# A routing front in one merged pass of sixteen steps, with forty identity transposes ahead of it

## The chip, the cores and the metric

One core of a Trainium2 chip runs the kernel. The metric is the device time of one execution in microseconds (us). Five engines matter: TensorE (PE, its weight loads PEld), VectorE (DVE), ScalarE (ACT), GpSimd (POOL), and SyncE (SP), which here only issues DMAs. Each runs its own instructions in order and waits for the others on semaphores.

## What is computed

Sixteen sequences of 256 tokens with 128 features go through four layers, each added to its input after a layer norm: causal attention with 16 heads, a mixture of experts ("f1"), rotary attention with 16 heads, and the same mixture again ("f2"). The change touches the mixture, which is, cut to its core (`x` of the reference's 16 x 256 tokens, normalised):

```python
logits = jnp.einsum('bsd,ed->bse', hidden_states, gate_w)          # 16 experts
scores = jax.nn.softmax(logits, axis=-1).transpose(0, 2, 1)
topk_w, topk_idx = jax.lax.top_k(scores, cap)                      # 32 tokens for each expert and sequence
x_tok = jnp.take_along_axis(hidden_states[:, None, :, :], topk_idx[..., None], axis=2)
h = jax.nn.gelu(x_tok @ Wg, approximate=False) * (x_tok @ Wu)
eo = (h @ Wd) * topk_w[..., None]                                  # scattered back and added
shared = (jax.nn.gelu(hidden_states @ Ws_g) * (hidden_states @ Ws_u)) @ Ws_d
```

## The kernel before

`expert_choice_ffn` (L606) runs a mixture as four stages with a barrier behind each: `share_and_route` (L642), which this text calls the **front**; `gather` (L940); `experts` (L1008); `combine` (L1124). It is called twice, for f1 and f2, so the front runs twice with the same code; in the trace the tiles of both are named `f_s_...`. All sequences stay in on-chip memory as `tokens`, [128 partitions, 32 tiles, 128 features], two tiles for each of the 16 sequences ("batches", b). A product in near-32-bit precision is made of three fast ones: both operands are split in a high part and a low part, and hi x hi, lo x hi and hi x lo are summed.

The front does two things. It computes the shared expert for all tokens, and it routes: logits, softmax, and for every expert the 32 best tokens of each batch. Before, it does them in two passes over the 16 batches, written out as each engine's own list:

- First pass. VectorE takes statistics of pairs of batches (`stats`, L734), POOL turns them into 1/deviation and offset (L691 to L699), ScalarE normalises (`norm`, L705, two ACTIVATEs a batch), TensorE transposes the two tiles of a batch (`turn`, L844) into a bank `Y`, ScalarE copies out the high part (`high`, L712), VectorE the low part (`low_x`, L744), and TensorE forms the logits (`logit`, L851): the tokens are the stationary operand, so 6 products of 16 columns a batch, each with its own load of 128 x 128 weights. The logits of all batches land in bank `L`.
- Second pass, one batch a step. TensorE: `up` (L860), 12 products of 256 columns into `G` and `U`, then `down` of the batch before (L868). A 32-bit product that is not split is two instructions in the trace, so the four of `down` are eight. ScalarE: Gelu of `G`. VectorE: one piece of the routing (`routing`, L807), then `hidden` (L748), then `add` (L755) of the batch before, from `Y` onto `tokens`. The pieces of routing are five of the softmax and then twelve of the search: four rounds of the eight greatest (`greatest`, L794) and, for each of two groups of experts' rows, their places (`find`, L799). The Exp stands behind Gelu number 2 on ScalarE, and TensorE turns the weights in slot 4.

At the end TensorE brings places and weights into slot order (L899), VectorE writes `of_expert` (L836) and `entry` (L840), and the barrier of the stage follows. ScalarE needs a table for Gelu and another for Exp; loading one is an ACT_TABLE_LOAD.

## Time and profile before

| | us |
|---|---|
| median of 3 runs | 1363.15 (1361.47 to 1364.08) |
| the profiled execution, its time | 1368.66 |
| its span, first to last instruction | 1366.9 |
| TensorE busy | 1256.7 (92%) |
| VectorE busy | 946.7 (69%) |
| ScalarE busy | 777.5 (57%) |
| GpSimd busy | 722.1 (53%) |
| mean granted clock of TensorE | 0.953 |

The profile is of one execution. TensorE has two clock levels, 1.2 and 2.4 GHz; the profile gives the granted one as a share of the higher, so 0.50 is 1.2 GHz. Busy time of matrix products counts their whole latency, and they overlap: what a product costs in a row of many is the distance from one start to the next. The time of a stage is read best from a view that cuts the span in stretches, and a wait from the timeline, where a row gives in brackets how long its engine stood idle before it and what ended that.

### The profile page before, as it was taken

To read this page: it belongs to the slowest core of one execution; us is meant where nothing else is said; L and a number is where in the kernel's file an instruction comes from. 1 tells how busy PE (TensorE), PEld (TensorE's weight loads), DVE (VectorE), ACT (ScalarE), POOL (GpSimd) and SP (SyncE) were. 2 spreads that over 40 slices of the span, in tenths; PEclk is the share of its full clock that TensorE was granted. 3 is DMA by queue.
4 is the path that set the end of the run, shared out by engine and by line. 5 is a ranking of instruction groups with operands and counts; after the bars stand their busy time and mean duration, and the time that the engine had idled before them with its cause. 6 is when DMAs were issued, how large, how long until landed. Compare 5 with 4: busy or idle time off the path is not lost. (4 is left out here: it accounts for less than half of the span.)

```text
span 1366.9 us, 37870 instructions
## 1 busy us (share of the span) xinstructions
PE 1256.7 (92%) x13002; PEld 1019.9 (75%) x13002; DVE 946.7 (69%) x3015; ACT 777.5 (57%) x2178; POOL 722.1 (53%) x813
## 2 busy tenths in 40 slices
PE   2999999997989997799999999999999997989996
PEld 1666666666976887687788878888887876976886
DVE  4888888885575457677777777777777764475456
ACT  1888888885435321566666666666666664435320
POOL 4555555543024210687777777777777763115210
PEclk9999999996799998899999999999999997799998
DMA  5000000000001302000000000000000000001202
GB/s 137 7 1 0 0 0 0 0 1 17 1 24 55 91 18 82 0 2 2 1 0 1 0 1 0 1 0 1 0 0 0 0 1 17 1 24 48 88 28 65
DMA packets 31654, 24.57 MB, mean 18 GB/s; under 512 B 3803, under 2 KB 29948, under 8 KB 31548
## 3 DMA queue, kind: packets, MB, share of 16 engines
q1 hardware_dynamic: 29020, 20.16, 5.1%
q10 hardware_dynamic: 2528, 3.15, 0.9%
q8 instruction: 48, 0.79, 0.2%
q14 instruction: 58, 0.48, 0.1%
HBM read 21.00 MB, written 2.29 MB: 17 GB/s over the span
## 5 line engine op out<-in xcount | busy, mean ns | idle before, releaser
L1473 ACT ACTIVATE b_prob<-b_S,b_shift 128x256 f32<-128x256 f32 x512 | 237.3, 481 | 197.7 <-DVE b_shift L1539 197.7
L1276 POOL TENSOR_TENSOR b_prob<-b_prob,b_r_sum 128x512 f32<-128x512 f32 x256 | 261.0, 1041 | 132.2 <-DVE b_r_sum L1546 131.9
L1539 DVE TENSOR_REDUCE b_shift<-b_S 128x2 f32<-128x512 f32 x256 | 158.8, 681 | 68.0 <-PE b_S L1353 67.8
L233 POOL TENSOR_TENSOR a_prob<-a_prob,a_shift 128x256 f32<-128x256 f32 (+1 forms) x128 | 103.3, 828 | 119.1 <-DVE a_shift L510 119.1
L1362 PE MATMUL b_K<-identity,b_prob 128*128 128x128 f32 x1024 | 133.7, 277 | 10.1 <-ACT b_v L1460 4.5
L1362 PEld LDWEIGHTS b_K<-identity,b_prob 128*128 128x128 f32 x1024 | 111.6, 141 | 24.4 <-issue 10.2
L1377 PE MATMUL b_K<-b_prob_t,b_v 128*64 128x256 f32 x1024 | 124.7, 385 | 1.7 <-DVE b_prob_t L1551 1.7
L315 PE MATMUL a_K<-identity,a_prob 128*128 128x128 f32 x768 | 116.2, 278 | 6.8 <-DVE a_o L528 6.8
L1473 ACT ACTIVATION_READ_ACCUMULATOR b_prob<-b_S,b_shift 128x1 f32 x512 | 108.4, 212 | 3.0 <-issue 3.0
L510 DVE CUSTOM_DVE_ANT_0 a_prob<-a_S,a_bias 128x256 f32<-128x256 f32 x256 | 107.5, 420 | 0.0
L1377 PEld LDWEIGHTS b_K<-b_prob_t,b_v 128*64 128x64 f32 x1024 | 68.4, 136 | 50.0 <-issue 20.6
L315 PEld LDWEIGHTS a_K<-identity,a_prob 128*128 128x128 f32 x768 | 85.4, 141 | 20.0 <-DVE a_o L528 13.6
L1551 DVE COPY b_prob_t<-b_K 128x512 f32<-128x512 f32 x128 | 88.1, 688 | 17.3 <-PE b_K L1362 9.9
L1087 DVE TENSOR_TENSOR f_e_hid<-f_e_act_g,f_e_U 128x512 f32<-128x512 f32 x64 | 44.0, 687 | 71.8 <-ACT f_e_act_g L1064 71.8
L936 POOL TENSOR_TENSOR f_w_w_lo<-f_w_w_in,f_w_w_hi 128x512 fp32r<-128x512 f32 x32 | 41.1, 1285 | 94.4 <-ACT f_w_w_hi L932 94.4
L1064 ACT ACTIVATE f_e_act_g<-f_e_G 128x512 f32<-128x512 f32 x64 | 38.3, 598 | 91.6 <-PE f_e_U L1117 91.6
L440 ACT COPY a_prob_t<-a_K 128x384 f32<-128x384 f32 x192 | 85.3, 481 | 8.8 <-PE a_K L315 8.7
L1353 PE MATMUL b_S<-b_rot 32*128 32x256 f32 x1024 | 86.7, 408 | 3.7 <-ACT b_prob L1473 3.0
L1270 POOL TENSOR_TENSOR b_rot<-b_scaled,b_turned 128x512 f32<-128x512 f32 x64 | 81.7, 1277 | 8.4 <-POOL b_turned L1267 6.3
L507 DVE CUSTOM_DVE_ANT_0 a_prob<-a_S,a_bias 128x128 f32<-128x128 f32 x256 | 72.6, 283 | 18.9 <-issue 18.8
L1267 POOL TENSOR_TENSOR b_turned<-b_swapped,b_turn_s 128x512 f32<-128x512 f32 x64 | 82.5, 1289 | 0.8 <-DVE b_swapped L1533 0.7
L1327 PE MATMUL b_K<-b_xt_hi,b_w_hi 128*128 128x256 f32 x252 | 78.1, 310 | 2.6 <-DVE b_xt_lo L1526 2.6
(222 smaller groups left out, 3322.2 us busy)
## 6 DMA issues: line engine op xcount, KB each, us to landing
f_w_w_in<-wg SPq DMA_DIRECT2D x32, 128.0 KB, 2.2
f_w_w_in<-wu SPq DMA_DIRECT2D x32, 128.0 KB, 2.2
f_w_w_down<-wd SPq DMA_DIRECT2D x32, 128.0 KB, 2.1
out<-tokens SPq DMA_DIRECT2D x1, 2048.0 KB, 8.7
a_bias<-a_bias_by_distance SPq DMA_DIRECT2D x32, 32.0 KB
a_bias<-a_bias_by_distance ACTq DMA_DIRECT2D x32, 32.0 KB
b_w_in<-b_wqk SPq DMA_DIRECT2D x1, 768.0 KB, 5.1
b_w_in<-b_wv SPq DMA_DIRECT2D x1, 512.0 KB
```

The costliest lines, as they stand in the source:

```text
L233: last = nc.gpsimd.tensor_tensor(two, two, shift[:, GH * (g % 2):GH * (g % 2) + 2, t:t + 1].broadcast_to([128, 2, cols.stop - cols.start]) ...
L315: last = nc.tensor.transpose(K[i][:, 128 * c:128 * c + 128], prob[g % 2][:, i, 128 * c:128 * c + 128], ident[:, :])
L440: nc.scalar.copy(prob_t[g % 2][i // 2][:, i % 2, :], K[i][:, 0:CAUSAL]).then_inc(s["pta"], 1)
L510: nc.vector.tensor_tensor_reduce(out=prob[g % 2][:, i, 128:CAUSAL], in0=S[i][:, 128:CAUSAL], in1=bias[:, g, i, :], scale=-SCALE, scalar=BI ...
L1267: nc.gpsimd.tensor_tensor(turned[:, :], swapped[g % 2][:, :], turn_s[:, :], ALU.mult).then_inc(s["tu"], 1)
L1276: nc.gpsimd.tensor_tensor(prob[at][:, :, :], prob[at][:, :, :], r, ALU.mult).then_inc(s["scaled"], 1)
L1353: last = nc.tensor.matmul(S[i][:, N * t:N * t + N], of[rows, g, 128 * t:128 * t + 128], of[rows, g, N:W], start=(part == 0), stop=(part == 1))
L1362: last = nc.tensor.transpose(K[i][:, N * kt + 128 * t:N * kt + 128 * t + 128], prob[at][:, t, 128 * kt:128 * kt + 128], ident[:, :])
L1377: last = nc.tensor.matmul(K[0][DH * e:DH * e + DH, N * p:N * p + N], v[par][:, kt, DH * h:DH * h + DH], prob_t[GH * (g % 2) + i][:, kt, :] ...
L1473: last = nc.scalar.activation(prob[at][:, t, :], S[i][:, N * t:N * t + N], ACT.Exp, bias=shift[:, at, t:t + 1], accum_out=total[:, at, t:t ...
L1539: nc.vector.tensor_reduce(shift[:, at, :], S[i][:, :].rearrange("p (t k) -> p t k", t=NH), AX.X, ALU.max, negate=True).then_inc(s["mx"], 1)
L1551: nc.vector.tensor_copy(prob_t[GH * (g % 2) + i][:, :, :], K[i][:, :].rearrange("p (k q) -> p k q", k=NH)).then_inc(s["ptv"], 1)
```

## The change

The front's two passes become one, of steps t = 0 to 15 (and 16 for the last down). The batches are normalised, turned, cast and split in pairs p = 0 to 7; pair t + 1 is turned in step t, behind the ups of batch t. Even pairs are normalised on ScalarE as before, odd pairs on POOL in two passes. Logits are formed for two pairs at once (q = 0 to 3, in steps 1, 3, 5 and 7), the other way round: the gate's weights are stationary, a batch of the four has 32 output rows, and 8 unsplit 32-bit products (the high and the low part of the tokens against the unsplit gate) give the logits transposed; ScalarE copies them, and two products with the identity turn them back (`turn_logits`). `gate_w` is loaded twice side by side to fill 32 columns. Softmax is in steps 8 and 9, the search in steps 10 to 15, two pieces a step. `Y` holds a pair, ScalarE copies it to `shared`, and POOL adds it to `tokens`; POOL also writes `of_expert`, ScalarE `entry`. And ahead of all this, TensorE makes forty transposes of the identity into `G`, which nobody reads.

```diff
     sb = lambda name, shape, dt=F32: ctx.enter_context(nc.sbuf_tensor(tag + name, shape, dt))
     bank = lambda name: ctx.enter_context(nc.psum_tensor(tag + name, [128, 512], F32))
-    C = 2 * F + E
+    LANE = 128 // BQ
+    C, SPLIT = 2 * F + LANE, 2 * F
     TWO, TILES = 2, 2 * NH
     PAIRS = NB // TWO
     ROUNDS = CAP // 8
-    W_SLOT, EXP_SLOT = 4, 2
-    w_in, w_hi, w_lo = sb("w_in", [128, C]), sb("w_hi", [128, C], F32R), sb("w_lo", [128, C], F32R)
+    SOFTMAX, WEIGH, SEARCH = 8, 9, 10
+    w_in, w_hi, w_lo = sb("w_in", [128, C]), sb("w_hi", [128, SPLIT], F32R), sb("w_lo", [128, SPLIT], F32R)
     w_down = sb("w_down", [128, FT, D])
     consts, gate = sb("consts", [128, 3]), sb("gate", [128, 1])
...
-    G, U, Y = ([bank(n + str(u)) for u in range(2)] for n in ("G", "U", "Y"))
-    L, W = bank("L"), bank("W")
+    G, U = ([bank(n + str(u)) for u in range(2)] for n in ("G", "U"))
+    T, LT, L, Y = bank("T"), bank("LT"), bank("L"), bank("Y")
...
+    of_pair = lambda p: slice(TILES * p, TILES * p + TILES)
+
+    def arriving(t):
+
+        return [p for p in (t + 1,) if p < PAIRS]
+
+    def complete(t):
+
+        return [q for q in range(NQ) if 2 * q + 1 in arriving(t - 1)]
...
-        for src, at in ((gate_w, 2 * F), (ws_g, 0), (ws_u, F)):
+        for src, at in ((gate_w, 2 * F), (gate_w, 2 * F + E), (ws_g, 0), (ws_u, F)):
             sp.dma_start(w_in[:, at:at + src.shape[1]], src).then_inc(s["w_loaded"], 16)
+        sp.dma_start(w_down[:, :, :], ws_d.rearrange("(t p) d -> p t d", p=128)).then_inc(s["d_loaded"], 16)
-        sp.dma_start(w_down[:, :, :], ws_d.rearrange("(t p) d -> p t d", p=128)).then_inc(s["d_loaded"], 16)
...
+        def deviations(p):
+            tiles = of_pair(p)
...
+        def norm(p):
+            tiles = of_pair(p)
+            nc.gpsimd.tensor_tensor(xn_all[:, tiles, :], x[:, tiles, :], mv[:, tiles, 0:1].broadcast_to([128, TILES, D]),
+                                    ALU.subtract).then_inc(s["xc"], 1)
+            pool.wait_ge(s["xc"], p // 2 + 1)
+            nc.gpsimd.tensor_tensor(xn_all[:, tiles, :], xn_all[:, tiles, :],
+                                    rstd[:, 1, tiles].rearrange("p (t a) -> p t a", a=1).broadcast_to([128, TILES, D]),
+                                    ALU.mult).then_inc(s["xnp"], 1)
...
+        def add(p):
+            tiles = of_pair(p)
+            pool.wait_ge(s["yc"], p + 1)
+            nc.gpsimd.tensor_tensor(x[:, tiles, :], x[:, tiles, :], shared[p % 2][:, :, :], ALU.add).then_inc(s["xadd"], 1)
+
+        added = 0
+        for p in range(0, PAIRS, 2):
+            deviations(p)
+            deviations(p + 1)
+            norm(p + 1)
+            if p >= 4:
+                add(added)
+                added += 1
         pool.wait_ge(s["o_loaded"], 32)
         nc.gpsimd.tensor_copy(of_batch[:, :, :], lies[:, :].rearrange("p (b a) -> p b a", a=1).broadcast_to([128, BG, 128]))
+        for p in range(added, PAIRS - 1):
+            add(p)
+        for g in range(NG):
+            pool.wait_ge(s["placed"], g + 1)
+            nc.gpsimd.tensor_tensor(of_expert[:, g, :, :],
+                                    token[:, g, :].rearrange("p (a c) -> p a c", a=1).broadcast_to([128, E, CAP]),
+                                    owns[:, :].rearrange("p (e a) -> p e a", a=1).broadcast_to([128, E, CAP]), ALU.mult)
+        add(PAIRS - 1)
...
-
-        def high(b):
-            act.wait_ge(s["xt"], b + 1)
-            nc.scalar.copy(xt_hi[:, b, :], Y[b % 2][:, 0:N]).then_inc(s["xth"], 1)
...
-        for b in range(NB):
-            if b + 1 < NB:
-                norm(b + 1)
-            high(b)
...
+        def high(p):
+            act.wait_ge(s["xt"], p + 1)
+            nc.scalar.copy(xt_hi[:, TWO * p:TWO * p + TWO, :], T[:, :].rearrange("p (b n) -> p b n", b=TWO)).then_inc(s["xth"], 1)
...
+        def copy_logits(q):
+            act.wait_ge(s["lgt"], q + 1)
+            need(act, s["lg"], q)
+            nc.scalar.copy(lt[:, :], LT[:, 0:N]).then_inc(s["ltc"], 1)
+
+        def copy_y(p):
+            act.wait_ge(s["y"], TWO * p + 2)
+            need(act, s["xadd"], p - 1)
+            nc.scalar.copy(shared[p % 2][:, :, :], Y[:, :].rearrange("p (t d) -> p t d", t=TILES)).then_inc(s["yc"], 1)
+
+        norm(0)
+        for p in arriving(0):
+            if p % 2 == 0:
+                norm(p)
+        act.wait_ge(s["w_loaded"], 64)
+        nc.scalar.copy(w_hi[:, :], w_in[:, 0:SPLIT]).then_inc(s["split"], 1)
+        high(0)
+        for t in range(NB + 2):
+            if t >= 3 and t % 2 == 1:
+                copy_y((t - 3) // 2)
+            if t < NB:
+                gelu(t)
+            for p in arriving(t):
+                high(p)
+            for p in arriving(t + 1):
+                if p % 2 == 0:
+                    norm(p)
+            for q in complete(t):
+                copy_logits(q)
+            if t == SOFTMAX:
                 act.wait_ge(s["low"], 1)
                 nc.scalar.activation(low[:, :, :], low[:, :, :], ACT.Exp).then_inc(s["exped"], 1)
+            if t == WEIGH:
+                act.wait_ge(s["turned"], 1)
+                nc.scalar.copy(left[0][:, :, :], T[:, :].rearrange("p (g n) -> p g n", g=NG)).then_inc(s["left0"], 1)
+        act.wait_ge(s["listed"], 1)
+        nc.scalar.copy(entry[:, :, :, :], L[:, 0:2 * NQ * E].rearrange("p (k q e) -> p k q e", k=2, q=NQ))
 
...
-        def low_x(b):
-            dve.wait_ge(s["xth"], b + 1)
-            nc.vector.tensor_tensor(xt_lo[:, b, :], Y[b % 2][:, 0:N], xt_hi[:, b, :].bitcast(F32), ALU.subtract).then_inc(s["xtl"], 1)
+        def low_x(p):
+            dve.wait_ge(s["xth"], p + 1)
+            two = slice(TWO * p, TWO * p + TWO)
+            nc.vector.tensor_tensor(xt_lo[:, two, :], T[:, :].rearrange("p (b n) -> p b n", b=TWO), xt_hi[:, two, :].bitcast(F32),
+                                    ALU.subtract).then_inc(s["xtl"], 1)
...
-        def add(b):
-            dve.wait_ge(s["y"], b + 1)
-            tiles = slice(NH * b, NH * b + NH)
-            nc.vector.tensor_tensor(x[:, tiles, :], x[:, tiles, :], Y[b % 2][:, 0:N].rearrange("p (t d) -> p t d", t=NH),
-                                    ALU.add).then_inc(s["xadd"], 1)
...
+        def shifted():
+            dve.wait_ge(s["lg"], NQ)
+            link(nc.vector.tensor_reduce(top[:, :], logits, AX.X, ALU.max))
+            linked()
+            nc.vector.tensor_tensor(low[:, :, :], logits, over(top[:, :]), ALU.subtract).then_inc(s["low"], 1)
+
+        def weighted():
+            dve.wait_ge(s["exped"], 1)
+            link(nc.vector.tensor_reduce(total[:, 0, :], low[:, :, :], AX.X, ALU.add))
+            linked()
+            link(nc.vector.reciprocal(total[:, 1, :], total[:, 0, :]))
+            linked()
+            for half in range(NH):
+                of_half = lambda ap: ap.rearrange("p (q h j) e -> p h q j e", q=NQ, h=NH)[:, half, :, :, :]
+                nc.vector.tensor_tensor(weight[:, half, :, :].rearrange("p (q j) e -> p q j e", q=NQ), of_half(low[:, :, :]),
+                                        of_half(over(total[:, 1, :])), ALU.mult).then_inc(s["weighed"], 1)
 
         def greatest(r):
+            if r == 0:
+                dve.wait_ge(s["left0"], 1)
             linked()
             for g in range(NG):
                 link(nc.vector.max(best[:, g, 8 * r:8 * r + 8], left[r % 2][:, g, :]))
+            if r + 1 == ROUNDS:
+                linked()
+                nc.vector.memset(gate[:, :], 0.0).then_inc(s["bested"], 1)
...
+            else:
+                linked()
+                nc.vector.tensor_copy(token[:, g, :], pos[:, g, :]).then_inc(s["placed"], 1)
...
-        for p in range(PAIRS):
-            if p + 2 < PAIRS:
-                stats(p + 2)
-            low_x(TWO * p)
-            low_x(TWO * p + 1)
-        for b in range(NB):
-            routing(b)
-            hidden(b)
-            if b > 0:
-                add(b - 1)
-        routing(NB)
-        linked()
-        nc.vector.tensor_copy(token[:, :, :], pos[:, :, :]).then_inc(s["placed"], 1)
-        add(NB - 1)
-        dve.wait_ge(s["placed"], 1)
-        dve.wait_ge(s["o_loaded"], 32)
-        for g in range(NG):
-            nc.vector.tensor_tensor(of_expert[:, g, :, :],
-                                    token[:, g, :].rearrange("p (a c) -> p a c", a=1).broadcast_to([128, E, CAP]),
-                                    owns[:, :].rearrange("p (e a) -> p e a", a=1).broadcast_to([128, E, CAP]), ALU.mult)
-        dve.wait_ge(s["listed"], 1)
-        nc.vector.tensor_copy(entry[:, :, :, :], L[:, 0:2 * NQ * E].rearrange("p (k q e) -> p k q e", k=2, q=NQ))
+        nc.vector.tensor_tensor(w_lo[:, :], w_in[:, 0:SPLIT], w_hi[:, :].bitcast(F32), ALU.subtract).then_inc(s["split"], 1)
+        low_x(0)
+        for t in range(NB):
+            for p in arriving(t + 2):
+                stats(p)
...
-        def turn(b):
-            pe.wait_ge(s["xn"], b + 1)
-            need(pe, s["xtl"], b - 1)
+        def turn(p):
+            pe.wait_ge(s["xnp"] if p % 2 else s["xna"], p // 2 + 1)
+            need(pe, s["xtl"], p)
+            for t in range(TILES):
+                last = nc.tensor.transpose(T[:, 128 * t:128 * t + 128], xn_all[:, TILES * p + t, :], ident[:, :])
+            last.then_inc(s["xt"], 1)
+
+        def logit(q):
+            pe.wait_ge(s["xtl"], 2 * q + 2)
+            need(pe, s["ltc"], q)
+            for k, xt in enumerate((xt_hi, xt_lo)):
+                for j in range(BQ):
+                    last = nc.tensor.matmul(LT[LANE * j:LANE * j + LANE, 0:N], w_in[:, 2 * F:C], xt[:, BQ * q + j, :].bitcast(F32),
+                                            start=(k == 0), stop=(k == 1))
+            last.then_inc(s["lgt"], 1)
+        def turn_logits(q):
+            pe.wait_ge(s["ltc"], q + 1)
+            of_lane = ident[:, :].rearrange("p (j r) -> p j r", r=LANE)[:, :, 0:E]
             for half in range(NH):
-                last = nc.tensor.transpose(Y[b % 2][:, 128 * half:128 * half + 128], xn_all[:, NH * b + half, :], ident[:, :])
-            last.then_inc(s["xt"], 1)
-
-        def logit(b):
-            pe.wait_ge(s["xtl"], b + 1)
-            for half in range(NH):
-                at, rows, cols = E * (NH * b + half), slice(128 * half, 128 * half + 128), slice(2 * F, C)
-                nc.tensor.matmul(L[:, at:at + E], xt_hi[:, b, rows], w_hi[:, cols], start=True, stop=False)
-                nc.tensor.matmul(L[:, at:at + E], xt_lo[:, b, rows], w_hi[:, cols], start=False, stop=False)
-                last = nc.tensor.matmul(L[:, at:at + E], xt_hi[:, b, rows], w_lo[:, cols], start=False, stop=True)
+                at = BQ * E * (NH * q + half)
+                last = nc.tensor.matmul(L[:, at:at + BQ * E], lt[:, 128 * half:128 * half + 128], of_lane, start=True, stop=True)
             last.then_inc(s["lg"], 1)
...
-            need(pe, s["xadd"], b - 1)
+            if b % TWO == 0:
+                need(pe, s["yc"], b // TWO)
...
-        turn(0)
-        pe.wait_ge(s["split"], 2)
-        for b in range(NB):
-            if b + 1 < NB:
-                turn(b + 1)
-            logit(b)
...
+        def turn_weights():
+            pe.wait_ge(s["weighed"], NH)
...
+                    last = nc.tensor.transpose(T[:, N * g + 128 * half:N * g + 128 * half + 128], tiles, ident[:, :])
+            last.then_inc(s["turned"], 1)
...
+            return last
+
+        for n in range(WARM):
+            nc.tensor.transpose(G[n % 2][:, 0:128], ident[:, :], ident[:, :])
+        turn(0)
+        pe.wait_ge(s["split"], 2)
+        for t in range(NB + 1):
+            if t < NB:
+                pe.wait_ge(s["xtl"], t // TWO + 1)
+                need(pe, s["hid"], t - 1)
+                up(t, G[t % 2], 0, "gg")
+                up(t, U[t % 2], F, "uu")
+            for p in arriving(t):
+                turn(p)
+            for q in complete(t):
+                logit(q)
+            if t == 1:
+                pe.wait_ge(s["d_loaded"], 48)
+            if t > 0:
+                down(t - 1)
+            for q in complete(t):
+                turn_logits(q)
+            if t == WEIGH:
+                turn_weights()
+        pe.wait_ge(s["bested"], 1)
+        list_slots(1, best)
+        list_slots(0, token).then_inc(s["listed"], 1)
```

How this moves instructions, at three places. TensorE, start of the front and step 1. Before, the first pass begins with:

```order
L848 MATMUL f_s_Y<-identity,f_xn_all 128x128 x4
L855 MATMUL f_s_L<-f_s_w_hi,f_s_xt_hi 128x16
L856 MATMUL f_s_L<-f_s_w_hi,f_s_xt_lo 128x16
L857 MATMUL f_s_L<-f_s_w_lo,f_s_xt_hi 128x16
L855 MATMUL f_s_L<-f_s_w_hi,f_s_xt_hi 128x16
L856 MATMUL f_s_L<-f_s_w_hi,f_s_xt_lo 128x16
L857 MATMUL f_s_L<-f_s_w_lo,f_s_xt_hi 128x16
L848 MATMUL f_s_Y<-identity,f_xn_all 128x128 x2
```

Now the front begins with:

```order
L966 MATMUL f_s_G<-identity 128x128 x40
L908 MATMUL f_s_T<-identity,f_xn_all 128x128 x4
L931 MATMUL f_s_G<-f_s_xt_hi,f_s_w_hi 128x256
L932 MATMUL f_s_G<-f_s_xt_lo,f_s_w_hi 128x256
L933 MATMUL f_s_G<-f_s_xt_hi,f_s_w_lo 128x256
```

and between the ups of batch 1 and those of batch 2 stand:

```order
L908 MATMUL f_s_T<-identity,f_xn_all 128x128 x4
L916 MATMUL f_s_LT<-f_s_xt_hi,f_s_w_in 32x256 x4
L916 MATMUL f_s_LT<-f_s_xt_lo,f_s_w_in 32x256 x4
L943 MATMUL f_s_Y<-f_s_w_down,f_s_hid 128x128 x4
L925 MATMUL f_s_L<-identity,f_s_lt 128x64 x2
```

The 96 products of 16 columns are gone, and ups stand right behind the first pair's transposes, with later pairs' transposes between them.

ScalarE, from the first normalised pair to step 1 now:

```order
L753 ACTIVATE f_xn_all<-tokens,f_s_offset,f_s_rstd 128x128 x4
L782 CAST f_s_w_hi<-f_s_w_in 128x512
L759 CAST f_s_xt_hi<-f_s_T 128x512
L764 ACT_TABLE_LOAD
L764 ACTIVATE f_s_act_g<-f_s_G 128x512
L759 CAST f_s_xt_hi<-f_s_T 128x512
L753 ACTIVATE f_xn_all<-tokens,f_s_offset,f_s_rstd 128x128 x4
L764 ACTIVATE f_s_act_g<-f_s_G 128x512
```

The normalisation of pair 2 stands behind the cast of pair 1 and ahead of the Gelu of step 1; before, all normalisation was done ahead of the first Gelu.

POOL, the last part of the front now (before, POOL ended it with the CAST of of_batch in the first pass):

```order
L720 TENSOR_TENSOR f_xn_all<-f_xn_all,f_s_rstd 128x512
L727 TENSOR_TENSOR tokens<-tokens,f_s_shared 128x512
L738 CAST f_of_batch<-f_s_lies 128x1024
L727 TENSOR_TENSOR tokens<-tokens,f_s_shared 128x512 x5
L743 TENSOR_TENSOR f_of_expert<-f_s_token,f_s_owns 128x512 x2
L727 TENSOR_TENSOR tokens<-tokens,f_s_shared 128x512
```

The last add stands behind both of_expert, so it is the last thing on POOL.

## Rows read from the trace of the kernel before

**Rows 1.** The page: span, and granted TensorE clock in 40 slices (tenths).
```profile
span 1366.9 us, 37870 instructions
...
PEclk9999999996799998899999999999999997799998
```
**Rows 2.** Busy time by stretch, first front; after the engines: granted clock, DMA share, GB/s.
```profile
321.80:326.40 4.60, 0.00 (x1) 0.00 (x1) 3.19 (x20) 1.47 (x4) 3.02 (x10) 0.50 0.32 83
326.40:353.20 26.80, 26.54 (x128) 25.77 (x128) 13.61 (x70) 18.72 (x47) 10.58 (x27) 0.50 0.03 8
353.20:394.80 41.60, 40.30 (x326) 39.97 (x325) 28.54 (x73) 12.78 (x19) 0.00 (x0) 0.93 0.00 1
394.80:396.90 2.10, 0.95 (x66) 0.67 (x65) 2.02 (x5) 0.00 (x0) 0.00 (x0) 1.00 0.03 8
```
**Rows 3.** Busy time by stretch, second front, 1144.4 to 1219.5 (five stretches, two shown).
```profile
1144.40:1147.40 3.00, 0.00 (x0) 0.00 (x0) 2.38 (x18) 0.00 (x0) 1.54 (x6) 1.00 0.35 99
1147.40:1149.06 1.66, 0.00 (x0) 0.00 (x0) 0.80 (x2) 1.46 (x4) 1.52 (x4) 0.53 0.30 69
...
sum 75.12, PE 67.76 PEld 66.37 DVE 47.37 ACT 32.97 POOL 13.59; mean PE 13.55 PEld 13.27 DVE 9.47 ACT 6.59 POOL 2.72
```
**Rows 4.** Timeline (start, us taken, engine), second pass of the first front.
```profile
367.12 0.46 PEld L893 LDWEIGHTS f_s_W<-identity,f_s_weight 128*128 128x128 f32 x4
...
370.80 0.36 PE L863 MATMUL f_s_G<-f_s_xt_hi,f_s_w_hi 128*128 128x256 f32 x1
...
372.28 1.05 PE L873 MATMUL f_s_Y<-f_s_w_down,f_s_hid 128*128 128x128 f32 x8
...
373.09 0.36 PE L863 MATMUL f_s_G<-f_s_xt_hi,f_s_w_hi 128*128 128x256 f32 x1
```
**Rows 5.** Timeline, head of the first front.
```profile
324.85 0.20 POOL L699 TENSOR_TENSOR f_s_offset<-f_s_offset,f_s_rstd 128x4 f32<-128x4 f32 x1
324.93 0.63 ACT L717 CAST f_s_w_hi<-f_s_w_in 128x528 fp32r<-128x528 f32 x1 [5.90 <-DMA f_s_w_in<-ws_u]
...
325.47 1.65 ACT L708 ACTIVATE f_xn_all<-tokens,f_s_offset,f_s_rstd 128x128 f32<-128x128 f32 x4
325.59 0.71 DVE L818 TENSOR_TENSOR f_s_w_lo<-f_s_w_in,f_s_w_hi 128x528 fp32r<-128x528 f32 x1 [1.25 <-ACT f_s_w_hi L717]
...
326.40 0.69 PE L848 MATMUL f_s_Y<-identity,f_xn_all 128*128 128x128 f32 x2 [6.09 <-ACT f_xn_all L708]
```
**Rows 6.** TensorE alone by stretch, end of the causal attention, and its timeline there.
```profile
311.90:314.90 3.00, 2.88 (x30) 1.00 0.00 0
...
318.00:321.80 3.80, 1.85 (x6) 0.51 0.00 0
...
313.57 1.27 PE L315 MATMUL a_K<-identity,a_prob 128*128 128x128 f32 x9
```
**Rows 7.** The same timeline: products of 32 output rows in four lanes.
```profile
311.90 0.86 PE L309 MATMUL a_K<-a_prob_t,a_v_pad 128*32 128x256 f32 x16 [0.74 <-ACT a_prob_t L440]
```
**Rows 8.** The page's groups: line engine op, out<-in xcount | busy, mean ns | idle before.
```profile
L1276 POOL TENSOR_TENSOR b_prob<-b_prob,b_r_sum 128x512 f32<-128x512 f32 x256 | 261.0, 1041 | 132.2 <-DVE b_r_sum L1546 131.9
...
L936 POOL TENSOR_TENSOR f_w_w_lo<-f_w_w_in,f_w_w_hi 128x512 fp32r<-128x512 f32 x32 | 41.1, 1285 | 94.4 <-ACT f_w_w_hi L932 94.4
```
**Rows 9.** Timeline, softmax in the second pass of the first front.
```profile
363.13 1.28 ACT L726 ACT_TABLE_LOAD   x1
...
364.82 1.16 PE L873 MATMUL f_s_Y<-f_s_w_down,f_s_hid 128*128 128x128 f32 x8 [1.30 <-DVE f_s_hid L752]
```
**Rows 10.** Timeline, search and tail of the first front on VectorE.
```profile
369.39 0.75 DVE L797 MAX8 f_s_best<-f_s_left 128x8 f32<-128x256 f32 x2
...
395.39 1.29 DVE L836 TENSOR_TENSOR f_of_expert<-f_s_token,f_s_owns 128x512 bf16<-128x512 f32 x2
```

96 lines of the change are left out of this document (33 added, 63 removed).

## The prediction

> **What bounds the kernel now.** I read the page first. The span is 1366.9 us and TensorE's granted clock is below full in a few slices only [rows 1]; two of these stretches are the routing front, which runs once in each of the two mixture parts. Then I cut the first front into stretches [rows 2]. The reader is to see four pieces: 4.6 us in which TensorE does nothing, 26.8 us of transposes and logits (TensorE busy 26.54 us, granted clock 0.50, the 1.2 GHz level), 41.6 us of up and down products at 0.93, and 2.1 us of listing. Their sum is 75.1 us. The second front sums to 75.12 us, but there the clock still stands at 1.00 (2.4 GHz) in its first 3.0 us [rows 3]. Both fronts lie wholly on the path: every other engine waits behind them, and a barrier ends each. So what a front gets shorter by, the kernel gets shorter by.
>
> In the 26.8 us TensorE is busy without being of use: in a batch it runs two transposes and six products of 16 columns, each of these as costly as a weight load at half clock. In the 41.6 us the pace is TensorE's: 373.09 less 370.80 is 2.29 us a step [rows 4], of which up has 1.48 (370.80 to 372.28) and down 0.81.
>
> **The change, part by part.** Per front, from the start of the stage.
>
> *Head.* The forty transposes need nothing but the identity, so they start with the stage. The first normalised pair comes later: the first deviation is done at 325.05 (324.85 + 0.20), four ACTIVATEs take 1.65 us [rows 5], so 326.7, or 4.9 us in. At the high clock four transposes load in 0.46 us [rows 4], 0.115 us each; at the low clock a pair takes 0.69 us of which one's own latency is 0.43 [rows 5], so about 0.26 each. Forty cost 4.6 us all high and 10.4 us all low: these are the bounds. The first front enters at 0.50 [rows 6]. If the clock comes after some 3 us (12 at 0.26, 28 at 0.115) the forty end at 6.3 us, 1.4 us after the pair was ready; I take this. Then turn(0) 0.46, its latency 0.2, the 512-column cast 0.63 and subtraction 0.71 [rows 5]: the first up product starts at 8.4 us. The w_hi cast behind norm(0), the fourth load on SyncE's queue and w_lo are all done within the forty (cast at 327.4, w_lo at 328.1); w_down is loaded sooner, nothing waits for it. In the second front the forty run high from the start, the pair is the later one at 4.9 us, and up starts at 6.9 us.
>
> Do transposes alone raise, or hold, the clock? In 311.90 to 314.90 TensorE ran 14 of them beside one group of small products (nine in a row at 313.57), and was granted 1.00 throughout; in the sparser work up to 321.80 it fell to 0.51 [rows 6]. That speaks for their counting. Against it: the pairs of the 26.8 us never raised it [rows 2], though they were thinly sown. In the Trainium skill, "TensorE: Matmul & The Clock Gate", Part 4 (PE-mode transpose), it says that the full clock does not engage for transpose mode, because it does not count as busy in the same way. By that rule the forty would cost 10.4 us and buy nothing; the trace, where the nine-in-a-row stretch keeps 1.00, leans the other way without deciding it. It is rival A.
>
> *Merged steps t = 0 to 7.* TensorE's work at the high clock: eight ups of 1.48 (11.8; twelve products, about 0.12 each), seven turns of 0.46 (3.2), seven downs of 0.81 (5.7) and four times the logits. These are now 8 products of 32 output rows and 256 columns in four lanes, in 32-bit, so 16 instructions. The nearest row is one of the same shape: 16 instructions in 0.86 us, 0.05 each [rows 7]; the other bound is the whole-array 0.12 of an up, 1.9 us. I take 0.88, the row of the same shape, and 0.36 for turning them back (4 instructions): 5.0 for four. Sum 25.7. Waits: turn(2) needs ScalarE's cast of pair 1 (0.63) and the four ACTIVATEs (1.65) after turn(1), 2.45 us with latency, with 1.48 of up in between: 1.0. For turns 4 and 6, 2.3 us lie in between: 0.15 each. A logit copy is twice late by 0.1. So 27.2 us.
>
> POOL is the engine to watch: a pair's deviations take 1.7, twice that and a two-pass normalisation of 2 x 1.04 make 5.5 us for two steps, and 6.8 with an add of 1.29 [rows 8]; TensorE takes 6.7 for two. It keeps up since it begins early. ScalarE has at most 2.9 in a step (gelu 0.6, cast 0.63, norm 1.65), VectorE 2.7.
>
> *Steps 8 and 9.* Step 8 is an ordinary one, 2.3. In step 9 the softmax is in TensorE's way: counted from the end of up(8), hidden(8), maximum and subtraction are done at 2.3, Exp at 2.95 (its table, 1.28 [rows 9], is loaded ahead), the copy of Y 3.6. TensorE has 2.3 of work: down(8) waits 1.3. Then VectorE's weights (0.7 + 0.35 + 0.84) come at 4.85, and TensorE waits 0.45 more, and turns them in 0.46. Step 9 is 4.5 us. Before, the same thing cost 1.3 [rows 9].
>
> *Steps 10 to 15* go at 2.29: 13.7. The adds have left VectorE (16 x 0.42), but it now does two pieces of the search in a step (0.75 for two maxima [rows 10], 0.9 for a find), with hidden 2.3 to 2.5 us: just over TensorE's 2.29, so the last hidden is some 1.3 us late.
>
> *Tail.* From the end of down(14): 1.3 wait, down(15) 0.8, then not this but POOL ends it: two of_expert at about 1.04 each (VectorE took 0.65 each, 1.29 for two [rows 10]) after the last token, and the last add 1.29. 5.5 us.
>
> Sum: 8.4 + 27.2 + 2.3 + 4.5 + 13.7 + 5.5 = 61.6 against 75.1: 13.5 us less. Second front: 1.5 less at the head, 60.1, so 15.0 less. Together 28.5 us. Nearly every hand-over stands in this at nothing, some ten a front on the path; for these I take off 0.5 and forecast a gain of **28 us**. The profiled execution, 1368.7 us, stands 5.5 above the median of the runs, 1363.15; taken from its own time the sum gives 1340.7, and from the median **1335 us**. All else (gather, experts, combine, attention) is as before; but their short clock dips can begin elsewhere, which is worth 3 us either way.
>
> **The rivals.**
> *A: the forty do not lift the clock.* They then cost 10.4 in place of 6.3 (+4.1), turn(0) 0.6 more, and the merged steps begin low. The products stage before ran low for 0.07 x 2 x 41.6 = 5.8 us [rows 2], which costs 2.9: first front +7.6. In the second, the clock falls 3.0 us in [rows 3] with 26 done: 14 x 0.145 = 2.0, less what the pair's readiness hides (0.3), +0.6 +2.9: +5.2. Gain 28 - 12.8: **1348 us**. For: the rule above and the sparse pairs of [rows 2]. Against: the stretch at 1.00 in [rows 6].
> *B: POOL sets the pace.* If its 512-column passes slow to twice (they run beside VectorE's stats and finds), two steps take 3.4 + 4.2 + 2.6 = 10.2 against 6.7 for the last two rounds, 7.5 for the first two, and the tail grows by 3.4: 2 x 3.5 + 2 x 0.8 + 3.4, about 12 a front. Gain 4: **1359 us**. Against: 256 executions average 1.04 beside a VectorE that is busy [rows 8].
> *C: slower: the clock stays at 0.50 through the merged steps,* as it did for 26.8 us of a busy TensorE [rows 2], since waits and 32-row products thin out the ups. At half speed the 44 us of work of steps 0 to 15 cost as much again, less the 2.9 in A's price and some 4 of waits that go: 37 a front, 74 over A, **about 1422 us**. It is slower than before from the point where some 15 us of low clock beyond A's come in each front (7.6 us of A's remaining gain, at half speed). Against: the same ups and downs rose within 5.8 us before, and still make up two thirds of the mix.
> That the change does not do what it says, that the merge does not overlap because one engine's order serialises it, is B with another engine.
>
> **How the numbers follow.** Forecast 0.74, A 0.16, B 0.06, C 0.04. Own range of the forecast: logits at 1.9 instead of 0.88 add 8 in all, the dips 3; all waits gone takes off 6. So 1327 to 1346; holding A too, the range is 1327 to 1350. A measurement tells about 0.2%, 2.7 us, from no change. Faster: forecast, A, and most of B, 0.95; same 0.01; slower 0.04.
>
> **What the profile after would show.** Fronts of 62 and 60 us; TensorE's clock at 1.00 by the first up product; turn(2) waiting about 1 us for ScalarE's xn_all; down(8) for ScalarE's copy of Y; POOL's last add ending the stage. Wrong if: the forty last over 8 us in the first front (A), turns of odd pairs wait for POOL (B), PEclk reads 0.5 in the middle (C), or the logit products take over 1.2 us.

## The result, and the profile after

The changed kernel takes **1341.5 us**, the median of 4 runs (1340.9 to 1347.3), against 1363.0 for the kernel before: ratio 0.9844, 95% interval 0.9818 to 0.9871, a gain of 21.5 us. A second measurement, in the experiments, gave 1339.0 us (6 runs), ratio 0.9825 (0.9800 to 0.9850), a gain of 24.7. The forecast was 1335 and 28.

The profiled execution took 1340.9 us, 0.6 us from its median. Span and granted clock, which answer to [rows 1]; the slices of 6 and 7 where the first front stood and the two of 7 of the second are gone:

```profile
span 1339.1 us, 37956 instructions
...
PEclk9999999998989998899999999999999999989998
```

The first front by stretch, as in [rows 2]. Here the cuts are at the events that the prediction summed: the first up product, the first of steps 8, 9 and 10, the end of down(14), the end of POOL's last add.

```profile
321.95:331.15 9.20, 7.66 (x45) 7.48 (x45) 5.33 (x31) 3.60 (x7) 7.12 (x17) 0.70 0.26 62
331.15:359.70 28.55, 27.76 (x260) 24.40 (x261) 15.78 (x60) 16.41 (x35) 18.64 (x30) 1.00 0.01 2
359.70:362.03 2.33, 2.33 (x23) 2.33 (x22) 0.56 (x1) 1.31 (x2) 0.00 (x0) 1.00 0.00 0
362.03:367.05 5.02, 3.21 (x28) 2.85 (x26) 4.22 (x8) 3.55 (x5) 1.26 (x1) 1.00 0.00 0
367.05:381.00 13.95, 13.95 (x123) 13.95 (x121) 11.92 (x40) 5.94 (x10) 3.85 (x3) 1.00 0.00 1
381.00:385.36 4.36, 2.27 (x75) 1.76 (x73) 1.95 (x7) 0.85 (x2) 3.31 (x3) 1.00 0.01 4
```

The reader is to see the clock column first: 0.70 in the head, 1.00 from the first up product to the end, where [rows 2] had 0.50 for 26.8 us and 0.93 after. Then the PE column: it is full in all rows but the head, the merged steps with the 0.8 us of one wait, step 9 (3.21 of 5.02) and the tail. The front is 63.4 us against 75.1.

The second front (the row answers to [rows 3]; six stretches, first and sum shown) is 61.4 us against 75.1:

```profile
1129.70:1136.90 7.20, 5.21 (x44) 4.79 (x45) 5.22 (x31) 3.65 (x7) 5.45 (x13) 1.00 0.32 80
...
sum 61.43, PE 54.74 PEld 50.09 DVE 39.67 ACT 31.66 POOL 34.12; mean PE 9.12 PEld 8.35 DVE 6.61 ACT 5.28 POOL 5.69
```

So the two fronts gave 11.7 and 13.7, together 25.4 us from profile to profile.

### The profile page after: what moved, and what is told of

Read it like the earlier page. It is cut to its first block and busy times, and to the rows that moved or that the text cites. A ratio compares the mean times of both kernels' runs of the same rounds, so it can differ in the third digit from the quotient of the medians.

```text
span 1339.1 us, 37956 instructions
## 1 busy us (share of the span) xinstructions
PE 1230.1 (92%) x13046; PEld 988.8 (74%) x13050; DVE 931.0 (70%) x2965; ACT 773.6 (58%) x2158; POOL 762.5 (57%) x849
```

## The experiments

To compare profiles of many kernels, the stage is measured here from POOL's first instruction in it to POOL's first of the gather behind it, barrier included (about 1 us more than the stretches above). "Low" is the time at a granted clock of 0.50 in the whole span, added up over stretches of 1 us. "Second" and "third" are the same kernel, measured and profiled again without an edit. All times in us.

| kernel | median (runs) | profiled | front 1 | front 2 | low |
|---|---|---|---|---|---|
| before | 1363.0 (4) | 1368.7 | 75.9 | 76.0 | 128 |
| before, second | 1362.4 (10) | 1366.7 | 75.3 | 75.6 | 118 |
| before, third | 1363.6 (8) | 1363.6 | 75.3 | 75.2 | 112 |
| before with the forty | 1363.9 (10) | 1363.9 | 75.2 | 75.6 | 103 |
| changed | 1341.5 (4) | 1340.9 | 64.4 | 62.3 | 58 |
| changed, second | 1339.0 (6) | 1339.6 | 63.5 | 63.9 | 55 |
| no transposes | 1343.8 (4) | 1344.8 | 64.4 | 64.4 | 75 |
| twenty transposes | 1340.6 (4) | 1345.5 | 64.0 | 65.4 | 73 |
| logits in the old form | 1357.0 (10) | 1356.2 | 74.1 | 72.5 | 78 |
| logits twice | 1348.9 (4) | 1346.2 | 67.3 | 67.0 | 54 |
| copy of Y first | 1341.3 (5) | 1338.9 | 65.4 | 64.1 | 54 |
| last add on VectorE | 1338.1 (5) | 1339.3 | 63.0 | 62.7 | 57 |
| weights turned later | 1337.3 (6) | 1339.7 | 62.8 | 61.4 | 62 |
| three edits together | 1333.8 (6) | 1330.7 | 61.0 | 61.1 | 47 |

### The forty transposes: none, twenty, and alone

```diff
-    WARM = 40
+    WARM = 0
```

> The changed kernel without the forty transposes; all else is the same. Theory (the forty lift the clock and stand mostly in time that TensorE would wait anyway): the first up product starts about 1.4 us sooner in the first front (the forty outlasted the first pair's normalisation by that), but the clock stays at 0.50 until several us into the merged steps; first front about +1 to +4 us against 63.4, second about +2 to +4 against 61.4, the whole kernel 3 to 8 us slower than the changed one, so 1344 to 1350 us. Rival (the up products of the merged steps lift the clock by themselves nearly at once, the forty are of no use): within 1 us of the changed kernel, the fronts at 62 and 61 us. Rival C in its weak form (without the forty the thinned-out mix never raises the clock): over 1380 us, granted clock 0.50 in the middle of both fronts.

Measured: 1343.8 us, ratio to before 0.9861 (0.9824 to 0.9899); 2.3 us above the changed kernel's first median and 4.9 above its second, each of few runs. TensorE alone by stretch (length, busy time with count, granted clock), first front:

```profile
327.10:334.40 7.30, 5.81 (x26) 0.50 0.08 13
334.40:337.00 2.60, 2.44 (x28) 0.94 0.00 0
```

Without the forty the clock is low through up(0) and half of up(1) and rises by itself at 334.5, 7.4 us behind the first turn. The first front costs the same as in the changed kernel: up(0) comes 1.6 us sooner (7.6 us into the stage against 9.2) and the low stretch eats that. The second costs 2.1 more than in the changed kernel's first profile, 0.5 more than in its second. The weak form of rival C is refuted for this mix: it lifts the clock without help.

The variant with 20 in place of 40:

> The changed kernel with twenty transposes of the identity in place of forty. They end before the first pair is normalised (about 5 us in), so the first up product starts 0.5 to 1.4 us sooner in the first front. Theory (what counts is that TensorE is busy up to the products): the clock in the first front comes later or as before, during the first steps, since TensorE stands idle for a moment between the twenty and turn(0); first front between -1 and +1.5 us against 63.4, second front within 1 us of 61.4, the kernel within 2 us of the changed one. If only a long unbroken row of transposes lifts the clock, this kernel has the times of the one with none.

Measured: 1340.6 us (0.9838, 0.9802 to 0.9875), not to be told from the changed kernel. The first up product starts at 329.01, 7.2 us in, and the clock is up by then:

```profile
321.80:325.60 3.80, 3.80 (x18) 0.50 0.39 109
...
326.70:331.00 4.30, 2.81 (x21) 0.96 0.14 22
```

So in the first front twenty transposes (4.5 us) and a turn behind a gap of 0.4 us did what forty did. In the second, which is entered at 1.00, they did not: the twenty end 2.5 us before the pair is ready, and from the first up product on (1139.41) the clock is low for 3.4 us; with one more such stretch behind step 9 that front is 65.4 us. Forty are no guarantee either: in 2 of the 7 kernels here that have them (logits twice, last add on VectorE) a stretch of 3.4 us falls on the first steps of the second front. With twenty, then with the forty and the last add on VectorE:

```profile
1139.40:1142.90 3.50, 3.49 (x17) 0.51 0.03 5
```
```profile
1136.00:1139.40 3.40, 3.38 (x17) 0.51 0.03 3
```

So the first front does not need all forty nor an unbroken row; what they are worth in the second the medians do not resolve.

The kernel before with the forty ahead of its first turn:

```diff
+        for n in range(40):
+            nc.tensor.transpose(G[n % 2][:, 0:128], ident[:, :], ident[:, :])
         turn(0)
```

> The kernel before with forty transposes of the identity ahead of its first turn, in both fronts; nothing else of the change. Theory (the gain of the change is the merge, since the old first phase is thinned out by products of 16 columns and by waits, and the clock does not stay up in it): the clock is raised at the end of the forty, falls back to 0.50 within the transposes and logits, and the kernel is 0 to 5 us slower than the one before, whose first turn now waits for the forty (1361 to 1368 us). Rival (the clock alone is the gain: once raised it stays at 1.00 through the first phase, which then takes about half of 26.8 us): 20 to 25 us faster than before, about 1340 us, and the merge is worth nothing by itself.

Measured: 1363.9 us, ratio 1.0005 (0.9986 to 1.0024). All engines by stretch, first front:

```profile
321.70:326.40 4.70, 4.70 (x23) 4.70 (x24) 2.38 (x18) 0.28 (x1) 3.07 (x11) 0.52 0.30 64
326.40:333.00 6.60, 5.52 (x46) 4.90 (x45) 4.94 (x26) 6.16 (x17) 2.74 (x8) 1.00 0.15 40
333.00:357.00 24.00, 24.00 (x119) 24.00 (x119) 10.57 (x49) 14.10 (x34) 7.69 (x19) 0.50 0.01 1
```

The clock was raised, and lost again at 333.1 in the middle of the products of 16 columns. Short waits stood before the fall (5.52 busy of 6.60 in the second row), but none behind it: TensorE was busy for 24.00 of the next 24.00 us and the clock stayed at 0.50. The clock alone is worth nothing to the old first phase, because that phase does not keep it.

### The form of the logits

The merged kernel, with products of 16 columns as before (24 for four batches), at the place of the new ones:

```diff
-            for k, xt in enumerate((xt_hi, xt_lo)):
-                for j in range(BQ):
-                    last = nc.tensor.matmul(LT[LANE * j:LANE * j + LANE, 0:N], w_in[:, 2 * F:C], xt[:, BQ * q + j, :].bitcast(F32),
-                                            start=(k == 0), stop=(k == 1))
...
+            for half in range(NH):
+                rows, cols = slice(128 * half, 128 * half + 128), slice(2 * F, SPLIT)
...
+                    b, at = BQ * q + j, E * (BQ * (NH * q + half) + j)
+                    nc.tensor.matmul(L[:, at:at + E], xt_hi[:, b, rows], w_hi[:, cols], start=True, stop=False)
+                    nc.tensor.matmul(L[:, at:at + E], xt_lo[:, b, rows], w_hi[:, cols], start=False, stop=False)
+                    last = nc.tensor.matmul(L[:, at:at + E], xt_hi[:, b, rows], w_lo[:, cols], start=False, stop=True)
```

> The changed kernel with the logits as products of 16 columns, 24 to four batches (hi x hi, lo x hi, hi x lo for each half batch), at the same place of the merged steps, in place of the 16 with 32 output rows, the copy and the four that turn them back. Theory (the merge and the clock are the larger part of the gain, the new form of the logits the smaller): at the high clock one of the 24 takes about 0.11 us (the kernel before with forty transposes ahead shows 0.11 between starts), 2.7 us for 24 against 1.76 that a logit step takes more than one without; four times a front, so each front 3 to 4 us longer, 67 and 66 us, and the kernel 6 to 8 us slower than the changed one: 1347 to 1350 us. Rival (the new form carries the gain: products of 16 columns thin TensorE's work out so far that the granted clock falls back to 0.50, as in the first phase of the kernel before): over 10 us a front longer, 1362 us or more.

Measured: 1357.0 us (0.9951, 0.9930 to 0.9972). It lies between theory and rival, nearer to the rival: fronts 9.7 and 10.2 us longer than in the changed kernel's first profile, not 3 to 4. The timeline of the first group of 24 shows both halves of it; these are two of its products, then by stretch the second group (at 1.00) and the rest of the first:

```profile
336.30 0.26 PE L912 MATMUL f_s_L<-f_s_w_lo,f_s_xt_hi 128*128 128x16 f32 x1
...
336.57 0.36 PE L911 MATMUL f_s_L<-f_s_w_hi,f_s_xt_lo 128*128 128x16 f32 x1
```
```profile
346.56:349.24 2.68, 2.68 (x27) 1.00 0.01 3
336.57:338.92 2.35, 2.35 (x13) 0.50 0.00 0
```

The clock falls at 336.5, in the middle of the group; 0.11 us from start to start becomes 0.21. TensorE's last wait, 0.79 us at turn(2), ended 1.8 us before; the changed kernel has the same wait and its clock does not fall. The two later falls, at 350.1 and 360.4, stand 0.9 and 1.3 us behind the second and the third group, and there no wait is near (behind the fourth there is no fall):

```profile
336.50:360.40 23.90, 23.90 (x168) 0.79 0.01 2
```

At the high clock the 24 take 2.68 us, and the whole step, from 344.57 to 350.14, takes 5.57 against 4.52: 1.05 more, 4.2 for four. The other 5.5 us of the first front go with low clock: 13.6 us of it between 336 and 364, which the changed kernel does not have. So the merge with the forty is by itself worth about 7 us of the gain, and the new form of the logits 16 to 18; by this split of the first front, somewhat more of that by the clock that it preserves than by its own shorter time.

The price of the new products by themselves was measured by running them twice:

```diff
-            for k, xt in enumerate((xt_hi, xt_lo)):
+            for k, xt in enumerate((xt_hi, xt_lo) * 2):
...
-                                            start=(k == 0), stop=(k == 1))
+                                            start=(k % 2 == 0), stop=(k % 2 == 1))
```

> The changed kernel with the 16 logit products of each four batches run a second time in place (the second pass overwrites the first with the same numbers). A logit step took 4.52 us against 2.76 without logits: 1.76, of which the products span 1.00 from their first start to the start of down. Theory (a product costs 0.057 us as it starts one behind the other, and the rest is fixed: the passage from products with 128 output rows to those with 32 and back, some 0.4 us, and turning back 0.36): the second 16 add 0.9 to 1.0 us a step, 3.6 to 4 us a front, the kernel 7 to 8 us slower than the changed one, about 1349 us. Rival (the whole extra belongs to the products): 1.4 a step, 5.6 a front, about 1353 us.

Measured: 1348.9 us, 7.4 above the changed kernel's first median (9.9 above its second), and a logit step of:

```profile
342.66 0.66 PE L908 MATMUL f_s_T<-identity,f_xn_all 128*128 128x128 f32 x4
343.25 0.64 PE L916 MATMUL f_s_LT<-f_s_xt_hi,f_s_w_in 128*32 128x256 f32 x8
...
344.57 0.61 PE L916 MATMUL f_s_LT<-f_s_xt_lo,f_s_w_in 128*32 128x256 f32 x8
345.12 1.16 PE L943 MATMUL f_s_Y<-f_s_w_down,f_s_hid 128*128 128x128 f32 x8
```

The second 16 add 0.87 us (1.87 from 343.25 to 345.12, against 1.00), 0.054 each: the 0.88 of the prediction, by the row of the same shape [rows 7]. The rest of what a logit step costs does not double. In the changed kernel that step runs, TensorE's stretches from the start of down to the next up:

```profile
340.36:341.18 0.82, 0.82 (x11) 1.00 0.00 0
341.18:342.75 1.57, 1.57 (x15) 1.00 0.00 0
342.75:343.34 0.59, 0.59 (x6) 1.00 0.00 0
343.34:344.34 1.00, 1.00 (x17) 1.00 0.03 8
344.34:345.33 0.99, 0.99 (x12) 1.00 0.00 0
345.33:345.70 0.37, 0.37 (x6) 1.00 0.00 0
```

These are down of a step without logits, then up, turn, logits, down and turning back of a step with them. Turn ahead of the logits takes 0.59 against 0.43 elsewhere, down behind them 0.99 against 0.82, the products 1.00 in place of 0.87: 0.46 us for the passage from 128 output rows to 32 and back. In the Trainium skill, "TensorEngine Tiling (Array Packing)", Key Properties, it says "Changing tiling mode (not just tile) drains the TensorE"; these rows fit that, at some 0.15 us at each of the three places.

### The waits of step 9

ScalarE's copy of Y(6, 7) moved ahead of the Exp:

```diff
-            if t >= 3 and t % 2 == 1:
+            if t >= 3 and t % 2 == 1 and t != WEIGH:
...
             if t == SOFTMAX:
+                copy_y((WEIGH - 3) // 2)
                 act.wait_ge(s["low"], 1)
```

> The changed kernel, with ScalarE's copy of Y(6, 7) ahead of the Exp in step 8, so that down(8) need not wait for it (1.07 us in the changed kernel). Theory (in step 9 VectorE's two weight multiplies end last, and TensorE waits for them with turn_weights whenever down(8) is done): the wait at down(8) goes and that at turn_weights grows from 0.74 to about 1.8; step 9 stays at 5.0 us, the kernel within 1 us of the changed one. Rival (the waits add up, each is a cost of its own): 1.07 us less in each front, 2.1 us in all.

Measured: 1341.3 us (0.9850, 0.9832 to 0.9867), as the theory has it. The wait at down(8) is gone, and turn_weights waits for all of it:

```profile
361.89 1.28 ACT L799 ACT_TABLE_LOAD   x1
...
363.18 0.63 ACT L799 ACTIVATE f_s_low<-f_s_low 128x512 f32<-128x512 f32 x1
...
364.95 0.76 DVE L856 TENSOR_TENSOR f_s_weight<-f_s_low,f_s_total 128x256 f32<-128x256 f32 x2
...
365.77 0.66 PE L953 MATMUL f_s_T<-identity,f_s_weight 128*128 128x128 f32 x4 [2.19 <-DVE f_s_weight L856]
```

From the start of up(9), turn_weights comes at 4.77 us here and at 4.61 in the changed kernel. Two things happened that the expectation did not have, and they cancel: the copy now stands ahead of the Exp's table load, so the Exp starts 0.7 us behind the subtraction that it needs; and the two weight multiplies take 0.76 us together in place of 1.29 (under the last heading). The fronts of this profile, 65.4 and 64.1 us, are longer than the changed kernel's because a stretch of 3.4 us at 0.50 stands behind step 9 in both.

The same, and turn_weights put one step later, between up(10) and down(9):

```diff
+            if t == WEIGH + 1:
+                turn_weights()
             if t > 0:
                 down(t - 1)
...
-            if t == WEIGH:
-                turn_weights()
```

> The changed kernel with ScalarE's copy of Y ahead of the Exp, and with turn_weights one step later, behind the up products of step 10 and ahead of down(9) (ScalarE copies the turned weights behind gelu(10)). Theory (in step 9 TensorE stands 1.07 + 0.74 us, since softmax and weights end at a time of their own, 4 us behind the last logit; work put in between fills it): down(8) does not wait, up(10) runs in what was the wait, turn_weights waits about 0.9 us and down(9) follows it; up(11) starts 1.0 to 1.4 us sooner than in the changed kernel, and each front is that much shorter if VectorE, which takes 2.3 to 2.5 us a step for the hidden product and two pieces of the search, is not late: 2 to 2.6 us in all. Rival (VectorE's search sets the end of steps 10 to 15, since it begins no sooner than before): under 0.5 us a front.

Measured: 1337.3 us (0.9807, 0.9784 to 0.9829), 1.7 below the changed kernel on the same chip. up(11) starts 6.41 us behind the start of up(9) (361.00), where the changed kernel takes 7.35: 0.94 less, just under the 1.0 to 1.4 that were expected. VectorE's last cast of a token comes 0.92 sooner too, counted from up(0) (50.22 against 51.14), so its search was not the bound, and the rival falls. The medians alone, 1.7 us apart, would not show it:

```profile
365.76 0.66 PE L953 MATMUL f_s_T<-identity,f_s_weight 128*128 128x128 f32 x4 [0.77 <-DVE f_s_weight L856]
...
366.49 1.16 PE L944 MATMUL f_s_Y<-f_s_w_down,f_s_hid 128*128 128x128 f32 x8
367.41 0.36 PE L932 MATMUL f_s_G<-f_s_xt_hi,f_s_w_hi 128*128 128x256 f32 x1
```

### The tail

```diff
-        add(PAIRS - 1)
...
-            if t >= 3 and t % 2 == 1:
+            if t >= 3 and t % 2 == 1 and t < NB:
...
+        tiles = of_pair(PAIRS - 1)
+        dve.wait_ge(s["y"], NB)
+        nc.vector.tensor_tensor(x[:, tiles, :], x[:, tiles, :], Y[:, :].rearrange("p (t d) -> p t d", t=TILES), ALU.add)
```

> The changed kernel with the last pair's addition on VectorE, straight from Y, in place of ScalarE's copy and POOL's addition behind the two of_expert. Theory (POOL's last add of 1.26 us is the last thing in the front): VectorE is done with its last token at about 383.0 in the first front and adds in 0.8 to 1.2 us beside POOL's second of_expert, which then ends the front: 0.9 to 1.26 us less in each front, the kernel 2 us faster than the changed one. Rival (VectorE and POOL slow each other down, or the barrier behind the front waits for something else): less than 0.4 us a front.

Measured: 1338.1 us (0.9816, 0.9792 to 0.9840), 3.4 and 0.9 below the changed kernel's two medians, so it is the timeline that shows the gain. Changed kernel, then this one, timeline of the tail:

```profile
381.93 2.21 POOL L743 TENSOR_TENSOR f_of_expert<-f_s_token,f_s_owns 128x512 bf16<-128x512 f32 x2 [1.02 <-DVE f_s_token L877]
...
382.48 0.58 ACT L775 COPY f_s_shared<-f_s_Y 128x512 f32<-128x512 f32 x1 [2.20 <-PE f_s_Y L943]
...
384.10 1.26 POOL L727 TENSOR_TENSOR tokens<-tokens,f_s_shared 128x512 f32<-128x512 f32 x1
386.29 0.33 SPq L1009 DMA_DIRECT2D f_w_w_in<-wg  x1
```
```profile
381.70 2.21 POOL L743 TENSOR_TENSOR f_of_expert<-f_s_token,f_s_owns 128x512 bf16<-128x512 f32 x2 [1.02 <-DVE f_s_token L876]
...
382.70 0.68 DVE L902 TENSOR_TENSOR tokens<-tokens,f_s_Y 128x512 f32<-128x512 f32 x1
...
384.83 0.33 SPq L1011 DMA_DIRECT2D f_w_w_in<-wg  x1
```

VectorE adds in 0.68 us beside POOL's of_expert, whose end now ends the stage. From the first of_expert to the next stage's first load it is 4.36 us in the changed kernel and 3.13 here: 1.2 us a front, as the theory has it.

### The three edits together, and the second looks

```diff
-    WARM = 40
+    WARM = 28
```

on top of the later weights and the last add on VectorE.

> The run before, with the last pair's addition on VectorE and 28 transposes of the identity in place of forty. If the parts add up: 1.2 us a front from the last addition, 1.0 to 1.3 from step 9, 0.7 in the first front from the shorter head; 5 to 6 us less than the changed kernel, 1335 to 1337 us. If the later weights bring nothing: about 1338.

Measured: **1333.8 us** (0.9782, 0.9757 to 0.9808), the fastest kernel here, 5.2 below the changed one on the same chip, as the parts add up (5 to 6). Its fronts are 61.0 and 61.1, though a low stretch of 3.4 us stands in the first steps of the second.

The changed kernel and the kernel before again, without an edit:

> The changed kernel, unchanged, for more runs and a second profile. The sum of the two fronts fell by 25.4 us from profile to profile, the medians by 21.5. Theory (the executions of both kernels differ by where the granted clock falls outside the fronts; the first profile of before was a slow one): fronts at 64.4 and 62.3 us from the first instruction of the stage to the first of the gather, within 1 us unless a low stretch falls into them, and the median within 1 us of 1341.5. Rival (the fronts themselves vary by several us between executions): fronts apart from the first profile's by over 2 us.

Measured: 1339.0 us. The fronts sum to 127.4, against 126.7 in its first profile; the second is 1.6 us longer, with a low stretch of 3.4 us right behind the waits of step 9. The median is 2.5 below the first, not within 1, so a median of this kernel is known to no better than 1 or 2 us.

> The kernel before, unchanged, for a second profile. Its profiled execution stood 5.5 us above its median, with the granted clock at 0.50 for 20.5 us where the second attention part begins; the changed kernel's has 17 us there. Theory: those low stretches differ from execution to execution, the fronts do not: both fronts at 75.1 us within 0.5, and the low stretch at the second attention part of another length. Rival: the long low stretch belongs to the kernel before in all its executions, and is one part of what the change gains.

Measured: 1362.4 us; fronts 75.3 and 75.6, and the low stretch at the second attention part again 20.5 us long. By this profile alone the rival was not excluded.

> The kernel before, unchanged, for a third profile. Its executions fall into two groups by their mean granted clock: 0.961 to 0.962 (1358 to 1361 us) and 0.955 to 0.957 (1365 to 1369 us); both profiles so far are of the second. If this one is of the first, it shows where some 12 us of low clock are missing: theory, outside the fronts, at the start of the second attention part (20.5 us low in both profiles); rival, inside the fronts, whose 75.5 us would then be 72 to 73, and the change would be worth that much less there.

Measured: 1363.6 us, profiled at 1363.6, between the two groups. The low time between 519 and 575 is 13.7 us in place of 23.9, the fronts stay at 75.3 and 75.2. So that stretch varies with the execution and not with the kernel; the changed kernel's two profiles have 17.1 and 13.7 there, that without transposes 20.5. The fastest executions of before (1358 to 1361 us, by their mean granted clock of 0.961 some 106 us of low clock) were never profiled, and where they save is open.

## Why the prediction was right, and where it was off

The mechanism of the sum was right: both fronts shorter because one pass of full TensorE work replaces two, the clock at 1.00 from the first up in both profiles, no step late for POOL. What the prediction had wrong is what the clock hangs on: it set it down to the forty, while most of it hangs on the form of the logits (below). The gain was forecast too large, 28 for 21.5 and 24.7. The terms of the sum, first front:

| term | forecast | measured |
|---|---|---|
| head | 8.4 | 9.2 |
| merged steps 0 to 7 | 27.2 | 28.55 |
| step 8 | 2.3 | 2.33 |
| step 9 | 4.5 | 5.02 |
| steps 10 to 15 | 13.7 | 13.95 |
| tail | 5.5 | 4.36 |
| sum | 61.6 | 63.4 |

*Head.* The parts of the forecast add to 8.3, not 8.4, and 1335 less 6 and 3 is 1326, not 1327; neither matters. Bounds of 4.6 and 10.4 us for the forty held: 7.1 in the first front, 4.6 in the second. The clock came after some 5.5 us, not 3, and a transpose at the low clock costs 0.21 (18 in 3.80 us with the twenty), not 0.26; together that is the 0.8 by which the forty end later (7.1 us in, not 6.3).

```profile
322.00 7.22 PE L966 MATMUL f_s_G<-identity 128*128 128x128 f32 x40 [1.56 <-PEq L31]
...
1129.78 4.56 PE L966 MATMUL f_s_G<-identity 128*128 128x128 f32 x40 [1.44 <-PEq L31]
```
```profile
325.00:327.00 2.00, 2.00 (x12) 2.00 (x11) 0.59 (x7) 1.80 (x5) 1.84 (x6) 0.50 0.79 201
327.00:328.00 1.00, 1.00 (x9) 1.00 (x8) 0.61 (x1) 0.36 (x1) 0.92 (x2) 0.77 0.22 56
328.00:331.00 3.00, 1.65 (x16) 1.42 (x13) 1.06 (x3) 1.29 (x2) 2.78 (x5) 1.00 0.11 26
```

*Rival A is refuted.* From 322.00 to 329.06 TensorE ran nothing but these transposes, and within them the granted clock went from 0.50 to 1.00. In the second front it stood at 1.00 for all forty. The rule of the Trainium skill, "TensorE: Matmul & The Clock Gate", Part 4 (PE-mode transpose), that the full clock does not engage for transposes, does not hold for these 128 by 128 ones in 32-bit: the clock engaged while nothing else ran. The measurement decides.

*But the forty are worth little.* The prediction priced the loss of the clock at 12.8 us. Taking the forty away cost 2.3 to 4.9, since the up products raise the clock by themselves, and taking 20 away cost nothing that the medians show.

*Merged steps.* A step without logits took 2.76 us, as forecast (1.48 + 0.46 + 0.81). A step with them was forecast at 3.99 and took 4.52. **This is the term that was mis-sized most:** the 16 products cost their 0.87, but 0.46 a step for changing between 128 and 32 output rows was not in the sum. Four of them are 1.8 us a front, and 1.35 is what the whole stretch was over; turn(2) waited 0.79 for ScalarE's xn_all, as forecast (1.0), while turns 4 and 6, forecast to wait 0.15, did not.

*Step 9.* down(8) waited 1.07 (1.3), turn_weights 0.74 (0.45):

```profile
335.47 0.66 PE L908 MATMUL f_s_T<-identity,f_xn_all 128*128 128x128 f32 x4 [0.79 <-ACT f_xn_all L753]
...
364.77 1.13 PE L943 MATMUL f_s_Y<-f_s_w_down,f_s_hid 128*128 128x128 f32 x8 [1.07 <-ACT f_s_shared L775]
...
366.64 0.66 PE L952 MATMUL f_s_T<-identity,f_s_weight 128*128 128x128 f32 x4 [0.74 <-DVE f_s_weight L855]
```

The weight multiplies were taken at 0.84 and took 1.29. That the first wait is no cost of its own was implicit in the sum, which counted to VectorE's end; moving the copy showed it.

*Tail.* 4.36 against 5.5: down(15) waited 0.3 us and not the 1.3 that the prediction gave it behind a late VectorE (steps 10 to 15 kept TensorE's pace, busy 13.95 of 13.95). So this term was too large by 1.1 us and hid part of what the others were short by; that the front came within 1.8 us of its sum is in part such luck. That POOL's last add ends the stage was right.

*Rival B*, POOL sets the pace: refuted; its passes took 1042 and 1123 ns, no turn of an odd pair waited. *Rival C* did not occur, but was nearer than its 0.04: with the logits in the old form the same merged steps lose the clock in both fronts, for 13.6 us each, and the kernel 16 to 18 us of its gain, by the clock and by the longer products together. The prediction's reason against C, that up and down make up two thirds of the mix, holds there too; it feared the products of 32 output rows as what might thin out the ups, and that they are what keeps the clock was not in its argument.

*From sum to median.* The profile of before stood 5.5 us above its median, of which 1.4 was in the fronts (151.9 against 150.5 in the third profile). Between the two profiles that stand at their medians, before's third and the changed kernel's second, the fronts gave 23.1 us and all else 0.9. The terms of the prediction came to 28.5 for both fronts, and the first two profiles show 25.4: 3.1 fell to the mis-sized terms, of which 0.5 had been taken off beforehand. Of the rest, 1 to 2 us go back to the untypical profile of before.

## What to carry to other kernels

A phase in which TensorE is busy with tiny products can lose the granted clock although it does not idle. Giving the tiny products a wide form, and putting them among large ones, gains twice: by their own time and by the clock. Warming the clock ahead of such a phase was useless here because the phase did not keep it, and worth 2.3 to 4.9 us ahead of one that raises it by itself: test with none and with half before keeping it. Where products of 32 output rows stand between products of 128, add about half a us for going there and back, and group them.
